# Scan decays from PSUM to SBUF in a fused mamba, SSM and experts kernel, and what the freed banks are given to

## The chip, the cores and the metric

The kernel runs on one core of a Trainium2 chip. The metric is device time in microseconds. Engines: PE (TensorE, matrix products), DVE (VectorE), ACT (ScalarE), POOL (GpSimd) and SP (SyncE, which here issues the DMAs). SBUF is the on-chip memory of 128 partitions; PSUM is the memory of eight banks that PE writes to. All numbers are float32.

## The reference

Eight sequences of 512 tokens with 256 features pass through two layers. Each layer is a mixer and a set of experts, each followed by a residual sum and a layer norm. Cut to what matters:

```python
# layer 0 mixer (mamba): 512 channels, 16 states
delta = softplus(dt_lo @ dt_w + dt_b)
def step(h, inp):
    d_t, B_t, C_t, x_t = inp
    dA = exp(d_t[..., None] * A)                  # decay: varies with the token
    h = h * dA + d_t[..., None] * B_t[:, None, :] * x_t[..., None]
    return h, sum(h * C_t[:, None, :], axis=-1)
...
# layer 1 mixer (SSM): 256 channels, 16 states
sigA = sigmoid(A)                                  # decay: one constant per channel and state
def step(h, inp):
    x_t, d_t = inp
    h = h * sigA + x_t[:, :, None] * d_t[:, None, :]
    return h, h.sum(axis=1) @ C_w.T + D_param * x_t
...
# layer 0 experts: a shared one, and 4 of 16 routed; layer 1 experts: 2 of 8 routed
```

## The kernel before

The program works sequence by sequence. `MIXERS` lists 16 mixers, eight of mamba ("m") and eight of SSM ("s"). A mixer is cut into pieces: projections, units of the scan, norms, routing, scatter and gather of the rows for the experts. The experts' work is cut into steps ("f", one `Sub` each). `merged()` puts both lists into one order by a table of costs, once, when the program is built. Every engine walks this same `ORDER` and does its share of each piece; semaphores hold the engines to each other, and an engine never takes a later piece first.

A *unit* is 128 channels by two states by 512 tokens. A mamba mixer has 32 units, an SSM mixer 16. For one unit:

- POOL (`scan_input`, L748) writes the scan's input, u times B, for both states into `ub`, a ring of four units in SBUF.
- ACT (`decays`) writes the decays, one state at a time, into the two PSUM banks `da0` and `da1`: for mamba exp(delta times A) (L838), for SSM a constant column copied 512 times (L842). It waits on `bank_free` for the state two before.
- DVE (`scan`): for mamba a `tensor_tensor_scan` of `da` with `ub` into `da` (L1059), a wait for its own result, then the product of `da` with the row C in SBUF into `ub` (L1063), and that twice. For SSM one scan per state, from `da` and `ub` into `ub` (L1057).
- POOL (`add_pair`, L756) adds the two states of a mamba unit; PE (`sum_states`) sums units into the bank `y_ps` by a matmul with the identity (L1304), or for SSM with a column of ones (L1312). Only then is the slot in `ub` free.

The eight PSUM banks are two for `da`, one each for `y_ps`, `mix` and `o_ps`, and three for the experts' gate/up products (`gu_ps`). All projections, transposes and router products of the mixers go through `mix`: PE fills it (`fill` waits until its last use has been drained) and DVE or ACT drains it. L1009 and L1014 are the convolution, which reads `mix` four times; L1222 ends the mixer's silu and reads `front_t` twice. L1204 adds an expert's row `gat` to `r`.

For an expert step, PE fills a bank of `gu_ps` (L1450 shared, L1457 routed), ACT takes the tanh (L858), DVE gates in two instructions (L1026, L1033), PE turns the result (L1426) for routed ones, ACT copies it, and PE multiplies it into `o_ps`. Scatters (L790) and gathers (L806) of rows are indirect DMAs that POOL issues.

The two instructions of the mamba unit, as DVE has them:

```python
link(nc.vector.tensor_tensor_scan(da[j][:], da[j][:], x, 0.0, ALU.mult, ALU.add))
...
nc.vector.tensor_tensor(x, da[j][:], rows["c"][:, slot, j], ALU.mult).then_inc(bank_free, 1)
```

## Time and profile before

| | |
|---|---|
| median of 3 runs | 3686.34 us (3684.25 to 3689.5) |
| the profiled execution | 3696.3 us |
| its span, first to last instruction | 3694.5 us |
| mean granted PE clock | 0.829 of full speed |
| busy | PE 2633.4 us, DVE 2281.7, POOL 1635.5, ACT 1261.8 |

The profile is of one execution. Its page gives busy time by engine, groups of instructions by line of the program, and a chain of waits followed back from the last instruction. In a group's row, `out<-in` are the program's tiles, then partitions by elements, the count, the busy time, the mean of one instruction in ns, and the idle time of the engine just before them with what ended it. A timeline row is one instruction: its start, its length, its engine and line. A window row sums the instructions in a stretch. Lengths of POOL instructions are rough.

### The profile page before, as it was taken

The page shows a single profiled execution, that of the slowest core. Times are in us where ns is not written, and L with a number is a line of the kernel's source. Part 1 is how long each engine was busy: PE and PEld are TensorE (multiplying, and loading weights), DVE is VectorE, ACT ScalarE, POOL GpSimd, SP SyncE. Part 2 cuts the span into 40 slices and gives each one's busy share as a digit, 9 for nine tenths or more (in the row PEclk, how much of TensorE's full clock was granted, in tenths as well). Part 3 has the DMA queues.
Part 4 walks back from the last instruction along what each step waited for, and adds up shares of the span by engine and source line. Part 5 has one row for each costly group of instructions (what it writes and reads, how often), then busy time and mean ns, then how long its engine had stood idle before and what let it go on. Part 6 is the DMA issues. An engine that isn't in the chain of part 4 may idle for free.

```text
span 3694.5 us, 33044 instructions
## 1 busy us (share of the span) xinstructions
PE 2633.4 (71%) x8218; PEld 1428.9 (39%) x8218; DVE 2281.7 (62%) x3764; ACT 1261.8 (34%) x2468; POOL 1635.5 (44%) x1063
## 2 busy tenths in 40 slices
PE   3555675654677657877757688857778869797876
PEld 1124343322445424453424433533435333343544
DVE  4977558774557775686697645677555545545232
ACT  2242243241244332442433234334332434423222
POOL 2755346455345454453465542465443253433010
PEclk6567886866888878898878898879989879988898
DMA  8122552113556324685542354665645566666576
GB/s 281 52 75 82 182 174 69 64 51 125 182 175 196 111 66 149 202 263 171 181 136 98 129 181 141 222 200 187 224 164 177 176 193 212 209 225 228 185 266 221
DMA packets 318043, 611.99 MB, mean 166 GB/s; under 512 B 35360, under 2 KB 163488, under 8 KB 317728
## 3 DMA queue, kind: packets, MB, share of 16 engines
q1 hardware_dynamic: 299424, 559.53, 46.7%
q0 software_dynamic: 18432, 50.36, 4.1%
q8 instruction: 70, 1.15, 0.1%
q14 instruction: 117, 0.96, 0.1%
HBM read 509.08 MB, written 100.66 MB: 165 GB/s over the span
## 4 chain that ended last, share of the span: by engine, by line
PE 33%; DVE 21%; issue 15%; DMA 10%; POOL 9%; ACT 3%; SPq 2%; DVEq 0%; POOLq 0%; ACTq 0%
PE gu_ps L1457 8%; DVE da L1059 7%; PE o_ps L1477 4%; DMA gu_w<-gu_in 4%; POOL ub L748 4%; PE mix L1293 4%; PE y_ps L1312 4%; POOL xs_dram L790 3%; PE gu_ps L1450 3%; DVE ub L1063 2%; PE y_ps L1304 2%; DVE r L1204 2%; DMA ys_dram<-yo 2%; POOL gat L806 2%; PE gu_ps L1426 1%
## 5 line engine op out<-in xcount | busy, mean ns | idle before, releaser
L748 POOL TENSOR_TENSOR ub<-u_buf,b_rows 128x1024 f32<-128x1024 f32 x256 | 605.1, 2364 | 566.0 <-PE y_ps L1304 416.8
L1457 PE MATMUL gu_ps<-gu_w,tx 128*128 128x352 f32 (+1 forms) x1604 | 725.9, 579 | 48.9 <-DMA gu_w<-gu_in 48.1
L1059 DVE TENSOR_TENSOR_SCAN da<-da,ub 128x512 f32<-128x512 f32 x512 | 625.6, 1222 | 134.6 <-ACT da L838 92.4
L1304 PE MATMUL y_ps<-ub,par 128*128 128x512 f32 x512 | 365.0, 814 | 446.8 <-POOL ub L756 237.7
L838 ACT ACTIVATE da<-delta,par 128x512 f32<-128x512 f32 x512 | 345.5, 691 | 467.3 <-DVE ub L1063 466.8
L756 POOL TENSOR_TENSOR ub<-ub 128x512 f32<-128x512 f32 x256 | 326.7, 1276 | 347.3 <-DVE ub L1063 346.9
L1477 PE MATMUL o_ps<-dn_w,tx 88*128 88x256 f32 (+1 forms) x1604 | 440.4, 399 | 51.5 <-issue 49.5
L1026 DVE SCALAR_TENSOR_TENSOR tanh_f<-tanh_f,gu_ps 128x256 f32<-128x256 f32 (+1 forms) x497 | 188.4, 379 | 464.6 <-ACT tanh_f L858 463.5
L865 ACT COPY tx<-gu_ps 128x512 f32<-128x512 f32 (+1 forms) x426 | 218.4, 513 | 591.4 <-PE gu_ps L1434 380.1
L1477 PEld LDWEIGHTS o_ps<-dn_w,tx 88*128 88x128 f32 (+1 forms) x1604 | 317.3, 201 | 236.9 <-issue 183.1
L1457 PEld LDWEIGHTS gu_ps<-gu_w,tx 128*128 128x128 f32 x1604 | 304.1, 211 | 221.0 <-issue 125.0
L1057 DVE TENSOR_TENSOR_SCAN ub<-da,ub 128x512 f32<-128x512 f32 x256 | 297.6, 1205 | 113.8 <-ACT da L842 96.6
L1063 DVE TENSOR_TENSOR ub<-da,c_rows 128x512 f32<-128x512 f32 x512 | 353.6, 691 | 22.2 <-DMA c_rows<-bc_dram 4.7
L1304 PEld LDWEIGHTS y_ps<-ub,par 128*128 128x128 f32 x512 | 110.1, 243 | 608.5 <-POOL ub L756 203.7
L806 POOL DMA_INDIRECT gat<-ys_dram,slots x192 | 184.3, 960 | 324.3 <-DMA ys_dram<-yo 188.9
L1426 PE MATMUL gu_ps<-par,h 128*88 128x128 f32 (+1 forms) x802 | 171.6, 298 | 200.9 <-DVE h L1033 200.9
L858 ACT ACTIVATE tanh_f<-gu_ps 128x256 f32<-128x256 f32 (+1 forms) x497 | 178.1, 359 | 359.8 <-PE gu_ps L1450 222.1
L1312 PE MATMUL y_ps<-ub,par 128*16 128x512 f32 x512 | 266.4, 652 | 18.8 <-DVE ub L1057 18.8
L790 POOL DMA_INDIRECT xs_dram<-xg,slots x192 | 187.1, 975 | 209.1 <-DVE slots L1195 156.6
L1426 PEld LDWEIGHTS gu_ps<-par,h 128*88 128x88 f32 (+1 forms) x802 | 97.4, 140 | 404.8 <-issue 387.5
L851 ACT COPY yo<-o_ps 128x256 f32<-128x256 f32 x302 | 111.9, 371 | 398.0 <-PE o_ps L1477 256.4
L1450 PE MATMUL gu_ps<-xgT,gu_w 128*128 128x256 f32 x768 | 194.7, 404 | 49.2 <-DMA gu_w<-sgu_in 41.2
(137 smaller groups left out, 3133.4 us busy)
## 6 DMA issues: line engine op xcount, KB each, us to landing
dn_w<-dn_in SPq DMA_DIRECT2D x401, 256.0 KB, 3.5
gu_w<-gu_in SPq DMA_DIRECT2D x198, 512.0 KB, 5.1
gu_w<-gu_in SPq DMA_DIRECT2D x203, 352.0 KB, 4.3
xs<-xs_dram SPq DMA_DIRECT2D x302, 128.0 KB, 3.5
ys_dram<-yo SPq DMA_DIRECT2D x302, 128.0 KB, 3.3
b_rows<-bc_dram SPq DMA_DIRECT2D x64, 512.0 KB, 5.5
c_rows<-bc_dram SPq DMA_DIRECT2D x64, 512.0 KB, 5.8
gu_w<-sgu_in SPq DMA_DIRECT2D x48, 512.0 KB, 4.2
```

What stands on the lines that cost most here:

```text
L748: nc.gpsimd.tensor_tensor(ub[:, v % UNIT_RING], src.to_broadcast([P, 2, L]), rows[what][:, slot], ALU.mult).then_inc(bx_done, 1)
L756: nc.gpsimd.tensor_tensor(x[:, 0], x[:, 0], x[:, 1], ALU.add).then_inc(paired, 1)
L790: nc.gpsimd.indirect_dma_start(xs_dram[layer][g % 2], bass.IndirectOffsetOnAxis(ap=slots[layer][:, g, at:at + 1], axis=0), xg[:, MIXER_NO[ ...
L838: nc.scalar.activation(da[j][:], delta[:, c], ACT.Exp, scale=neg_a[:, c, s:s + 1]).then_inc(da_done, 1)
L1059: link(nc.vector.tensor_tensor_scan(da[j][:], da[j][:], x, 0.0, ALU.mult, ALU.add))
L1063: nc.vector.tensor_tensor(x, da[j][:], rows["c"][:, slot, j], ALU.mult).then_inc(bank_free, 1)
L1304: nc.tensor.matmul(y_ps[:], ident, ub[:, v % UNIT_RING, 0], start=(k % 4 == 0), stop=(k % 4 == 3)).then_inc(reduced, 1)
L1312: nc.tensor.matmul(y_ps[0:NST, :], onecol[:, NST - 1 - st:2 * NST - 1 - st], ub[:, v % UNIT_RING, j], start=(k == 0 and j == 0), stop=(k = ...
L1426: last = nc.tensor.transpose(bank[0:n, j * P:(j + 1) * P], h[:, no % H_RING, j * n:(j + 1) * n], ident)
L1450: last = nc.tensor.matmul(bank[:, which * D:(which + 1) * D], w[:, lo:lo + P], xgT[:, k, s.n * D:(s.n + 1) * D], start=(k == 0), stop=(k = ...
L1457: last = nc.tensor.matmul(bank[:, 0:n], tx[:, (first - 2) % TX_RING, 1, k], w[:, k * n:(k + 1) * n], start=(k == 0), stop=(k == KD - 1))
L1477: last = nc.tensor.matmul(o_ps[:, 0:D], tx[0:rows_n, (i - 1) % TX_RING, 0, j], w[0:rows_n, j * D:(j + 1) * D], start=(s.first and j == 0), ...
```

## The change

- `da` is a tensor in SBUF, a ring of two units of two states. ACT writes both states of a unit with the exponential, the second from element 1 on; element 0 of the second state is set to zero once, by POOL, at the start.
- A mamba unit is one scan of 1024 elements over both states; the zero makes the second state start afresh. It works in place in `ub`, signals `scanned`, and one product of 1024 with the rows C follows, in place too, which signals `unit_done`.
- ACT waits for the scan of the unit two before, not for a product.
- SSM scans read the decay column in SBUF directly, repeated by a stride of zero. ACT does nothing for them.
- The two PSUM banks go to a second `mix` bank, with a drain semaphore each, and a fourth bank of `gu_ps`. Where the single bank implied a wait, PE now states it.
- The memory in SBUF that is set aside for the descriptors of POOL's DMAs is 8192 bytes per partition.

```diff
-UNIT_RING, GU_RING, DN_RING, XS_RING, YO_RING, H_RING, TX_RING, BANKS = 4, 3, 3, 6, 3, 3, 3, 3
+UNIT_RING, GU_RING, DN_RING, XS_RING, YO_RING, H_RING, TX_RING, BANKS = 4, 3, 3, 6, 3, 3, 3, 4
+MIX_BANKS, DA_RING = 2, 2
...
+        da = sb("da", [P, DA_RING, 2, L])
...
-        da = [ps(f"da{i}") for i in range(2)]
-        y_ps, mix, o_ps = ps("y_ps"), ps("mix"), ps("o_ps")
+        y_ps, o_ps = ps("y_ps"), ps("o_ps")
+        mix_ps = [ps(f"mix{i}") for i in range(MIX_BANKS)]
         gu_ps = [ps(f"gu_ps{i}") for i in range(BANKS)]
...
+        def mix_at(p):
+            return mix_ps[MIX[p] % MIX_BANKS]
+
+        def drained(p):
+
+            return mix_drained[MIX[p] % MIX_BANKS]
+
+        def uses(p):
+
+            return MIX[p] // MIX_BANKS + 1
...
+            nc.gpsimd.memset(da[:, :, 1, 0:1], 0.0)
...
-                pool.wait_ge(bank_free, units_scanned(v))
+                pool.wait_ge(unit_done, v + 1)
...
-            def decays(kind, b, k):
-                v = UNIT[kind, b, k]
-                if kind == "m":
-                    act.wait_ge(delta_done, 2 * MAMBA_NO[b] + 1 + (k // 4 == CB - 1))
+            def decays(b, k):
+
+
+                m = mamba_unit(b, k)
+                act.wait_ge(delta_done, 2 * MAMBA_NO[b] + 1 + (k // 4 == CB - 1))
+                act.wait_ge(scanned, max(m - DA_RING + 1, 0))
+                c = (k // 4) % 4
                 for j in range(2):
-                    n = state_bank(v, j)
-                    act.wait_ge(bank_free, max(n - 1, 0))
-                    if kind == "m":
-                        c, s = (k // 4) % 4, 8 * (k // 16) + 2 * (k % 4) + j
-                        nc.scalar.activation(da[j][:], delta[:, c], ACT.Exp,
-                                             scale=neg_a[:, c, s:s + 1]).then_inc(da_done, 1)
-                    else:
-                        c, s = k % 2, 2 * (k // 2) + j
-                        nc.scalar.copy(da[j][:], decay[:, c, s:s + 1].to_broadcast([P, L])).then_inc(da_done, 1)
+                    s = 8 * (k // 16) + 2 * (k % 4) + j
+                    nc.scalar.activation(da[:, m % DA_RING, j, j:], delta[:, c, j:], ACT.Exp,
+                                         scale=neg_a[:, c, s:s + 1]).then_inc(da_done, 1)
...
-                    decays("m", p[1], p[2])
-                elif name == "su" and p[2] < US:
-                    decays("s", p[1], p[2])
+                    decays(p[1], p[2])
...
-            def scan(kind, b, k):
-                v = UNIT[kind, b, k]
+            def scan(b, k):
+                v, m = UNIT["m", b, k], mamba_unit(b, k)
+                x = ub[:, v % UNIT_RING]
+                dve.wait_ge(da_done, 2 * (m + 1))
+                dve.wait_ge(bx_done, v + 1)
+                nc.vector.tensor_tensor_scan(flat(x), flat(da[:, m % DA_RING]), flat(x), 0.0, ALU.mult,
+                                             ALU.add).then_inc(scanned, 1)
+                dve.wait_ge(scanned, m + 1)
+                half, slot = k // 16, k % 4
+                dve.wait_ge(rows_loaded["c", slot], 16 * ROWS_NO["rows", ("m", b), half, "c", slot])
+                nc.vector.tensor_tensor(x, x, rows["c"][:, slot], ALU.mult).then_inc(unit_done, 1)
+
+            def scan_ssm(b, k):
+                v = UNIT["s", b, k]
+                dve.wait_ge(bx_done, v + 1)
                 for j in range(2):
-                    n = state_bank(v, j)
-                    dve.wait_ge(da_done, n + 1)
-                    if j == 0:
-                        dve.wait_ge(bx_done, v + 1)
-                    x = ub[:, v % UNIT_RING, j]
-                    if kind == "s":
-                        nc.vector.tensor_tensor_scan(x, da[j][:], x, 0.0, ALU.mult, ALU.add).then_inc(bank_free, 1)
-                        continue
-                    link(nc.vector.tensor_tensor_scan(da[j][:], da[j][:], x, 0.0, ALU.mult, ALU.add))
-                    half, slot = k // 16, k % 4
-                    if j == 0:
-                        dve.wait_ge(rows_loaded["c", slot], 16 * ROWS_NO["rows", ("m", b), half, "c", slot])
-                    nc.vector.tensor_tensor(x, da[j][:], rows["c"][:, slot, j], ALU.mult).then_inc(bank_free, 1)
+                    x, s = ub[:, v % UNIT_RING, j], 2 * (k // 2) + j
+                    last = nc.vector.tensor_tensor_scan(x, decay[:, k % 2, s:s + 1].to_broadcast([P, L]), x, 0.0,
+                                                        ALU.mult, ALU.add)
+                last.then_inc(unit_done, 1)
...
-                pe.wait_ge(mix_drained, MIX[p])
-
-            def project(w, lo, src, blocks, rows_n=P):
+                pe.wait_ge(drained(p), MIX[p] // MIX_BANKS)
+
+            def project(mix, w, lo, src, blocks, rows_n=P):
...
+                    pe.wait_ge(drained(("xpj", p[1])), uses(("xpj", p[1])))
...
+                    pe.wait_ge(drained(turned_rows), uses(turned_rows))
...
+                    pe.wait_ge(drained(("xp", b, KD - 1)), uses(("xp", b, KD - 1)))
...
+                    pe.wait_ge(drained(("cy", b, KD - 1)), uses(("cy", b, KD - 1)))
...
-    nc = bacc.Bacc("TRN2", target_bir_lowering=False, num_devices=1)
+    nc = bacc.Bacc("TRN2", target_bir_lowering=False, num_devices=1, dynamic_dma_scratch_size=8192)
```

In all other places `mix` becomes `mix_at(p)` and `mix_drained` becomes `drained(p)` with `uses(p)`, with no other effect.

`ORDER` and its costs are the same. What changes on an engine is which instructions stand in a piece. DVE, first mamba mixer, before, around the drain of `y_ps` (L1072; `da0` and `da1` are PSUM banks):

```order
L1059 SCALAR_TENSOR_TENSOR da0<-da0,ub 128x512 [waits bx_done,da_done]
L1063 TENSOR_TENSOR ub<-da0,c_rows 128x512 [waits c_loaded1,dve_step]
L1059 SCALAR_TENSOR_TENSOR da1<-da1,ub 128x512 [waits da_done]
L1063 TENSOR_TENSOR ub<-da1,c_rows 128x512 [waits dve_step]
L1072 SCALAR_TENSOR_TENSOR y<-xc,par,y_ps 128x512 [waits reduced]
```

The same place now (`da` and `ub` both in SBUF):

```order
L1064 SCALAR_TENSOR_TENSOR ub<-da,ub 128x1024 [waits bx_done,da_done]
L1069 TENSOR_TENSOR ub<-ub,c_rows 128x1024 [waits c_loaded1,scanned]
L1087 SCALAR_TENSOR_TENSOR y<-xc,par,y_ps 128x512 [waits reduced]
L1064 SCALAR_TENSOR_TENSOR ub<-da,ub 128x1024 [waits bx_done,da_done]
L1069 TENSOR_TENSOR ub<-ub,c_rows 128x1024 [waits c_loaded2,scanned]
```

Four instructions of 512 have become two of 1024, and neither reads PSUM. DVE, start of the first SSM mixer, before:

```order
L1076 TENSOR_TENSOR y_ps<-y,y_ps 128x512 [waits y_drained,reduced]
L1078 TENSOR_TENSOR y<-y_ps,z_g 128x512 [waits mix_drained,dve_step]
L1057 SCALAR_TENSOR_TENSOR ub<-da,ub 128x512 [waits bx_done,da_done]
L1057 SCALAR_TENSOR_TENSOR ub<-da,ub 128x512 [waits da_done]
L1248 TENSOR_TENSOR xg<-xg,mix 128x512 [waits hid_loaded0,mix_filled] x2
```

and now (`par` holds the decay columns, in SBUF):

```order
L1091 TENSOR_TENSOR y_ps<-y,y_ps 128x512 [waits y_drained,reduced]
L1093 TENSOR_TENSOR y<-y_ps,z_g 128x512 [waits mix_drained1,dve_step]
L1076 SCALAR_TENSOR_TENSOR ub<-par,ub 128x512 [waits bx_done]
L1076 SCALAR_TENSOR_TENSOR ub<-par,ub 128x512
L1268 TENSOR_TENSOR xg<-xg,mix 128x512 [waits hid_loaded0,mix_filled] x2
```

The scans have the same size and place; the wait for ACT (`da_done`) is gone, and the first operand comes from SBUF.

## Rows read from the trace of the kernel before

**Rows 1.** The page: busy time of each engine, and the chain that ended last by engine.

```profile
PE 2633.4 (71%) x8218; PEld 1428.9 (39%) x8218; DVE 2281.7 (62%) x3764; ACT 1261.8 (34%) x2468; POOL 1635.5 (44%) x1063
...
PE 33%; DVE 21%; issue 15%; DMA 10%; POOL 9%; ACT 3%; SPq 2%; DVEq 0%; POOLq 0%; ACTq 0%
```

**Rows 2.** Groups by line and form: count | busy us, mean ns | idle before, and what ended it.

```profile
L1059 DVE TENSOR_TENSOR_SCAN da<-da,ub 128x512 f32<-128x512 f32 x512 | 625.6, 1222 | 134.6 <-ACT da L838 92.4 <-POOL ub L748 41.7
L748 POOL TENSOR_TENSOR ub<-u_buf,b_rows 128x1024 f32<-128x1024 f32 x256 | 605.1, 2364 | 566.0 <-PE y_ps L1304 416.8 <-DMA b_rows<-bc_dram 147.9
L1063 DVE TENSOR_TENSOR ub<-da,c_rows 128x512 f32<-128x512 f32 x512 | 353.6, 691 | 22.2 <-DMA c_rows<-bc_dram 4.7
...
L1057 DVE TENSOR_TENSOR_SCAN ub<-da,ub 128x512 f32<-128x512 f32 x256 | 297.6, 1205 | 113.8 <-ACT da L842 96.6 <-POOL ub L748 16.3
...
L1204 DVE SCALAR_TENSOR_TENSOR r<-gat,wts,r 128x256 f32<-128x256 f32 x192 | 130.1, 680 | 159.7 <-DMA gat<-ys_dram,slots 111.0 <-DMA r<-r_dram 44.0
...
L1033 DVE TENSOR_TENSOR h<-tanh_f,gu_ps 128x256 f32<-128x256 f32 x294 | 123.7, 421 | 14.1 <-PE o_ps L1470 0.5 <-DVE tanh_f L1026 0.4
...
L1222 DVE SCALAR_TENSOR_TENSOR xc<-front_t 128x512 f32<-128x512 f32 x32 | 33.3, 1041 | 0.7 <-ACT front_t L882 0.6
```

**Rows 3.** Timeline of DVE, then of POOL, 119 to 124 us: start, us, engine, line.

```profile
119.94 1.22 DVE L1059 TENSOR_TENSOR_SCAN da<-da,ub 128x512 f32<-128x512 f32 x1
...
123.66 1.22 DVE L1059 TENSOR_TENSOR_SCAN da<-da,ub 128x512 f32<-128x512 f32 x1
...
117.78 2.35 POOL L748 TENSOR_TENSOR ub<-u_buf,b_rows 128x1024 f32<-128x1024 f32 x1
...
121.30 2.35 POOL L748 TENSOR_TENSOR ub<-u_buf,b_rows 128x1024 f32<-128x1024 f32 x1
```

**Rows 4.** Timeline from 309 us and from 1436 us.

```profile
309.35 2.35 POOL L748 TENSOR_TENSOR ub<-u_buf,b_rows 128x1024 f32<-128x1024 f32 x1
...
309.76 1.98 DVE L1170 TENSOR_TENSOR_SCAN binc<-ones_e,nblk 128x16 f32<-128x16 f32 x1
...
1436.54 7.58 DVE L1222 SCALAR_TENSOR_TENSOR xc<-front_t 128x512 f32<-128x512 f32 x1
1436.63 2.35 POOL L748 TENSOR_TENSOR ub<-xp,c_rows 128x1024 f32<-128x1024 f32 x1
...
1441.22 2.34 POOL L748 TENSOR_TENSOR ub<-xp,c_rows 128x1024 f32<-128x1024 f32 x1
```

**Rows 5.** Two lines by themselves: duration in ns, min/median/max.

```profile
L1222 DVE SCALAR_TENSOR_TENSOR xc<-front_t x32: 680/683/7581, 26.6 to 2257.0; 128x512 f32<-128x512 f32 x32
...
L1204 DVE SCALAR_TENSOR_TENSOR r<-gat,wts,r x192: 458/485/5268, 1171.8 to 3685.5; 128x256 f32<-128x256 f32 x192
```

**Rows 6.** Windows, L1059 alone: window, its length, DVE busy (scans), PEclk, DMA share, GB/s.

```profile
72.00:222.50 150.50, 70.85 (x59) 0.60 0.16 58
555.50:630.70 75.20, 36.60 (x30) 0.64 0.12 36
724.70:748.10 23.40, 12.21 (x10) 0.75 0.23 67
1264.60:1333.50 68.90, 36.64 (x30) 0.78 0.19 66
1974.00:2042.90 68.90, 36.66 (x31) 0.78 0.20 66
2512.30:2590.90 78.60, 31.81 (x27) 0.91 0.51 153
261.40:303.00 41.60, 17.09 (x14) 0.59 0.00 0
1926.00:1942.00 16.00, 7.28 (x7) 0.52 0.31 98
```

**Rows 7.** Who waited for whom: us in total, times, longest.

```profile
DVE tanh_f L1026 <- ACT tanh_f L858: 463.5, 208, 12.7
...
DVE front_t L1009 <- PE mix L1293: 115.8, 28, 14.9
```

More of the change, by code:

```diff
@@ L500, in build @@
         hid_loaded = [sem(f"hid_loaded{i}") for i in range(2)]
-        mix_filled, mix_drained = sem("mix_filled"), sem("mix_drained")
+        mix_filled = sem("mix_filled")
+        mix_drained = [sem(f"mix_drained{i}") for i in range(MIX_BANKS)]
         tanh_done, silu_done = sem("tanh_done"), sem("silu_done")
@@ L869, in piece @@
                 name = p[0]
+                mix = mix_at(p) if p in MIX else None
                 if name == "f":
@@ L1109, in route @@
                 if i == 0:
+                    p = ("rt", layer, b, 0)
+                    mix = mix_at(p)
                     width = e if layer else e + 1
@@ L1211, in piece @@
                 name = p[0]
+                mix = mix_at(p) if p in MIX else None
                 if name == "f":
@@ L1314, in sum_states, with turn @@
                                          stop=(k == US - 1 and j == 1)).then_inc(reduced, 1)
-            def turn(src, k):
+            def turn(mix, src, k):
                 for t in range(TT):
@@ L1323, in piece @@
                 name = p[0]
+                mix = mix_at(p) if p in MIX else None
                 if name == "f":
@@ L1330, in piece @@
                     pe.wait_ge(x_loaded[no % 2], 16 * (no // 2 + 1))
-                    project(w_in, m * P, [x_in[:, no % 2, k] for k in range(KD)], KD).then_inc(mix_filled, 1)
+                    project(mix, w_in, m * P, [x_in[:, no % 2, k] for k in range(KD)], KD).then_inc(mix_filled, 1)
                 elif name == "xpj":
@@ L1335, in piece @@
                     pe.wait_ge(silu_done, MAMBA_NO[b] * CB + CB)
-                    project(w_x, 0, [xc[:, k] for k in range(CB)], CB, XD).then_inc(mix_filled, 1)
+                    project(mix, w_x, 0, [xc[:, k] for k in range(CB)], CB, XD).then_inc(mix_filled, 1)
                 elif name == "dt":
@@ L1348, in piece @@
                     fill(p)
-                    project(w_in, DI + c * P, [x_in[:, MAMBA_NO[b] % 2, k] for k in range(KD)], KD).then_inc(mix_filled, 1)
+                    project(mix, w_in, DI + c * P, [x_in[:, MAMBA_NO[b] % 2, k] for k in range(KD)], KD).then_inc(mix_filled, 1)
                 elif name == "out":
@@ L1392, in piece @@
                     if m == 0:
-                        pe.wait_ge(mix_drained, MIX["ctr", b, KD - 1] + 1)
-                    project(w_pin, m * P, [x2T[:, b % 2, k] for k in range(KD)], KD).then_inc(mix_filled, 1)
+                        pe.wait_ge(drained(("ctr", b, KD - 1)), uses(("ctr", b, KD - 1)))
+                    project(mix, w_pin, m * P, [x2T[:, b % 2, k] for k in range(KD)], KD).then_inc(mix_filled, 1)
                 elif name == "sdl":
```

81 lines of the change are left out of this document (42 added, 39 removed).

## The prediction

> **What bounds the kernel now.** I read the page's busy times and its chain first, then the groups by line and form, then the timeline of one dense stretch, then every instruction of VectorE that reads two SBUF tensors, and last the windows in which units of the scan follow each other closely.
>
> No engine is full. PE is busy 71% of the span, DVE 62%, POOL 44%, ACT 34%; the chain of waits is spread over PE 33%, DVE 21% and POOL 9% [rows 1]. So the bound changes by stage, and the question is which stages are DVE's.
>
> A mamba unit is two states. DVE runs a scan of 1222 ns and a multiplication of 691 ns for each; POOL makes the unit's input in 2364 ns and, in an instruction of its own, adds the two states [rows 2]. In a dense stretch two scans of the same place in neighbouring units start at 119.94 and 123.66, so DVE takes 3.72 us a unit; POOL starts two inputs at 117.78 and 121.30, 3.52 us apart, with one addition between them [rows 3]. DVE and POOL are thus both nearly full there, side by side. That side by side is what I examine.
>
> DVE and POOL do not always run side by side in this trace. A DVE scan of 16 elements (some 0.18 us at 151 ns and 2.1 ns an element, an estimate from L1059 and the fixed part worked out below) started at 309.76 while POOL's input of 309.35 was running, and ended at 311.74, just behind POOL's end at 311.70. The line L1222, 0.68 us alone, took 7.58 us at 1436.54: POOL ran three inputs back to back from 1436.63 to 1443.56 [rows 4]. What these two have in common, and the scans of rows 3 have not, is that both inputs of the DVE instruction lie in SBUF. L1222 reads front_t twice; the scans and multiplications of a mamba unit read one operand from the PSUM bank da. The ordinary price of the collision shows in the means: L1222 has a median of 683 ns and a mean of 1041, L1204 a median of 485 and a mean of 680, and both read two SBUF tensors; L1063 (one from PSUM) has a mean of 691 ns, its solo time [rows 2, 5]. The Trainium skill, page "SBUF — State Buffer", section "Who interferes with whom", states that a VectorE instruction with two SBUF inputs and a GpSimd instruction that reads SBUF exclude each other for a whole instruction; by that rule the price below is a floor for dense work, and rows 4 agree.
>
> **The change, part by part.**
>
> *Decays into SBUF.* Now the scan (L1064 of the new file) reads da and ub, the multiplication (L1069) ub and c_rows, the SSM scan (L1076) the decay column and ub: two SBUF inputs each. All 256 units of mamba and 128 of SSM pass from instructions that run beside POOL to ones that do not. POOL's L748 and L756 read two SBUF operands as before.
>
> A mamba unit then costs DVE time plus POOL time. DVE: the fixed part of an instruction is 151 ns, from 421 ns at 256 elements (L1033) and 691 at 512 (L1063) [rows 2]. A scan of 1024 is 2 x 1222 - 151 = 2293 ns, a multiplication 2 x 691 - 151 = 1231, together 3.52 us. POOL: 3.52 us, its spacing in rows 3. Sum 7.0 us, against 3.72 today. Nothing of it can hide behind its counterpart; POOL's part can hide behind DVE's other work and its idle time.
>
> *Dense stretches.* I look for stretches whose units follow each other in less than 7.0 us. Six large ones [rows 6] hold 29, 15, 5, 15, 15 and 13 units (half of the scans counted) in 150.5, 75.2, 23.4, 68.9, 68.9 and 78.6 us. 92 x 7.0 = 644 less 465.5 gives **+178 us**. Ten small ones of 3 to 7 units, the first and the last of them in rows 6, hold 40 units and add **+64**. Sum **+243**. This lets POOL use all of DVE's other work and idle time there. Bounds: about +120, if the units beside a stretch take up half of it (the ring has four units, so work can shift by some); with none of the idle time used each of the 132 units pays 3.5 - 0.3 = 3.2 us, +422. I take +243, which needs no credit for either.
>
> *Elsewhere.* 124 mamba units with two instructions each and 256 SSM scans meet POOL by chance. The nearest rows are the means above their medians: 0.36 us for L1222, 0.20 for L1204 [rows 2, 5]; I take 0.3. Mamba: 124 x 2 x 0.3 = 74. SSM: 256 x 0.3 = 77, of which half, since PE has the most work in those stages. **+113**. Bounds: 0 if PE covers it all, and rival B's figure.
>
> *One scan for two.* Two fixed parts of 151 ns go per unit, 0.30 us. In dense stretches the 7.0 already has it; for the other 124 units **-37**. A source in SBUF instead of PSUM changes 691 ns into 683 [rows 2, 5], some 8 ns: nothing. The Trainium skill, page "VectorE: DVE Perf Modes", section "The TRN2 errata — SBUF-src ops pay a fixed extra latency per instruction", has a fixed part of 58 cycles for SBUF and 120 for PSUM at 0.96 GHz, 65 ns; by that estimate 512 instructions would give back 33 us more, which the rows do not bear out.
>
> *Decays two units deep, and none copied for SSM.* ACT no longer waits for the multiplication of the state two before, and L842 goes. DVE waits 92.4 us for L838 and 96.6 for L842 in all [rows 2]. These waits lie outside the dense stretches. Bounds -189 and 0; I take a third, as DVE holds 21% of the chain but over 60% of the busy time, **-60**. ACT's own time is idle anyway at 34%.
>
> *Second mix bank, fourth gate/up bank.* PE may fill the next projection while DVE drains the last. DVE waits 115.8 us for PE at L1009, but mostly for the matmuls themselves [rows 7]. For the gate/up banks: PE turns h of sub i-1 (L1426) ahead of filling sub i+1, so the routed experts wait for the gating of i-1 with three banks or four; only shared ones gain a step. **-20**, bounds -100 and 0. The new waits on PE (dt for xpj, rt for tr, sdl for xp, so for cy) say what the single bank implied: nothing.
>
> *Half the descriptor memory for POOL's DMAs.* L790 and L806 are 384 instructions. Nothing in the rows shows them waiting for descriptors; I cost it at nothing, and at up to +30 if some 0.08 us came on each.
>
> Sum: 243 + 113 - 37 - 60 - 20 = +239. The profiled execution took 3696.3 us (span 3694.5), 10.0 above the median of 3686.3; so 3696.3 + 239 - 10 = **3925 us**, +6.5%.
>
> **Rivals.**
>
> *A, faster: the collisions find room.* What decides is the wait per mamba unit. POOL is idle 56% of the span, and DVE waits 463.5 us at L1026 for ACT alone [rows 7]; if POOL's work slid into such gaps the waits would be small, and merging (256 x 0.30 = 77), the decays (60) and the banks (20) would remain: 3696.3 - 157 - 10 = 3529. It takes over if the waits stay under 157 us, 0.6 us a unit. Against it: where units are dense, DVE has no such gap: 3.72 us a unit is hardly less than its four instructions (2 x 1222 + 2 x 691 ns = 3.83, their ends overlapping the next starts) [rows 2, 3]. Chance 0.08.
>
> *B, much slower: what is queued behind a blocked scan.* Gate work (L1026, then L1033) stands behind the scans in DVE's order, and PE's transposes L1426 behind it. POOL can hold DVE for several instructions in a row, 7.58 us in rows 4. If each unit outside the dense stretches waits half of POOL's part: 124 x 1.76 = 218, and 128 SSM units x 1.18 = 151. With 243 that is 612, less 37 and 60: 3696.3 + 515 - 10 = 4201. For it: DVE has 464 us of waits at L1026 already, so the loop through the experts is sensitive. Against it: that same wait absorbs lateness where ACT or PE is late anyway. Chance 0.25.
>
> *C, about as now:* the dense stretches lose, and PE-bound stages behind them, which start with more experts' work finished, give it back: 3690. Against it: the experts' place in every engine's order is fixed, and PE can run ahead by the banks only. Chance 0.05.
>
> *D, the collision does not hold for these forms* (a scan so long, or a broadcast column as operand). Then A's time. The scan in rows 4 reads a constant and was blocked, so I give it 0.02.
>
> **How the numbers follow.** Forecast 0.60, A and D 0.10, B 0.25, C 0.05. The forecast's own range, from its bounds (dense +120 to +422, the rest moving little), is 3790 to 4110. The full range must leave out no more than 0.2: A and D's 0.10 at the bottom and the worst of B at the top, so 3760 to 4260. A change under 0.2%, 7 us, is what a measurement of this kernel could not tell from none. Faster 0.10, same 0.03 (most of C), slower 0.87.
>
> **What would show it.** In the new profile: the scan of 1024 has a mean well above 2293 ns, 3.5 us or more, in dense stretches the unit's pace is about 7.0 us instead of 3.72, and DVE's busy time rises by several hundred us though it does less. POOL's L748 or L756 (L761, L769 in the new file) lengthen too. ACT falls by about the 144 us of L842. Dense windows grow most. Wrong: a mean of the scan near 2.3 us; or dense pace near 3.5 us; or a mean above 3.5 and a time near the old one (then C).

## The result, and the profile after

The changed kernel takes 3942.6 us (median of 4 runs, 3937.3 to 3965.6) against 3685.3: slower, ratio 1.0716, 95% interval 1.0676 to 1.0756. The profiled execution took 3965.6 us, span 3963.7, which is 23 us above the median and the slowest of the four; the comparisons below between traces carry that much. The kernel before has medians of 3685 to 3692 us in the measurements of this document, so a difference of medians from two of them carries some us as well.

The page of the changed kernel: busy time by engine, then the chain by engine.

```profile
PE 2653.1 (67%) x8218; PEld 1454.0 (37%) x8218; DVE 2711.3 (68%) x3252; ACT 1118.6 (28%) x2212; POOL 2046.7 (52%) x1064
...
PE 25%; DVE 24%; issue 21%; POOL 13%; DMA 9%; ACT 3%; SPq 2%; DVEq 0%; POOLq 0%; ACTq 0%
```

DVE executes 512 instructions fewer and is busy 2711 us instead of 2282; POOL has one instruction more and is busy 2047 us instead of 1636 [rows 1]. Neither got new work. PE's granted clock fell from 0.829 to 0.805 in the mean, but its busy time grew by 20 us only (2633.4 to 2653.1), so the clock is not what costs 257 us. The chain has moved from PE (33 to 25%) to DVE (21 to 24%) and POOL (9 to 13%).

The groups that answer to [rows 2]. L761 and L769 are POOL's input and addition (L748 and L756 before), L1064 and L1069 the scan and the product of 1024, L1076 the SSM scan.

```profile
L761 POOL TENSOR_TENSOR ub<-u_buf,b_rows 128x1024 f32<-128x1024 f32 x256 | 769.1, 3005 | 471.2 <-PE y_ps L1324 322.1 <-DMA b_rows<-bc_dram 147.9
L1064 DVE TENSOR_TENSOR_SCAN ub<-da,ub 128x1024 f32<-128x1024 f32 x256 | 740.1, 2891 | 143.2 <-ACT da L851 83.9 <-POOL ub L761 58.9
L1069 DVE TENSOR_TENSOR ub<-ub,c_rows 128x1024 f32<-128x1024 f32 x256 | 539.2, 2106 | 10.0 <-DMA c_rows<-bc_dram 1.2
L769 POOL TENSOR_TENSOR ub<-ub 128x512 f32<-128x512 f32 x256 | 470.9, 1839 | 379.0 <-DVE ub L1069 379.0
...
L1076 DVE TENSOR_TENSOR_SCAN ub<-par,ub 128x512 f32<-128x512 f32 x256 | 388.4, 1562 | 34.7 <-POOL ub L761 34.6
```

The scan has a mean of 2891 ns where two scans of 512 less one fixed part give 2293, the product 2106 instead of 1231, the SSM scan 1562 instead of 1205. POOL's input has gone from 2364 to 3005 ns, its addition from 1276 to 1839. The excess sits in the records of both engines: as the next rows show, each counts the time that it stood started and blocked.

A dense stretch of the changed kernel, in order of time (start, us, engine, line):

```profile
96.42 2.24 POOL L769 TENSOR_TENSOR ub<-ub 128x512 f32<-128x512 f32 x1
97.46 3.34 DVE L1064 TENSOR_TENSOR_SCAN ub<-da,ub 128x1024 f32<-128x1024 f32 x1
98.62 4.32 POOL L761 TENSOR_TENSOR ub<-u_buf,b_rows 128x1024 f32<-128x1024 f32 x1
...
100.84 3.19 DVE L1069 TENSOR_TENSOR ub<-ub,c_rows 128x1024 f32<-128x1024 f32 x1
...
102.91 2.24 POOL L769 TENSOR_TENSOR ub<-ub 128x512 f32<-128x512 f32 x1
103.95 3.35 DVE L1064 TENSOR_TENSOR_SCAN ub<-da,ub 128x1024 f32<-128x1024 f32 x1
```

This is one unit, 97.46 to 103.95, 6.49 us, where [rows 3] had 3.72. Read it as a relay. POOL's addition of 96.42 ends at 98.66, and the scan that started at 97.46 can run; it ends at 100.80. POOL's input had started at 98.62 and now runs; it ends at 102.94. The product had started at 100.84 and ends at 104.03. POOL's addition had started at 102.91, and so on. At every moment one of the two engines does work and the other stands.

The six windows of [rows 6], the same units in the changed kernel:

```profile
72.70:269.60 196.90, 90.11 (x30) 0.58 0.12 41
637.50:742.50 105.00, 43.88 (x16) 0.61 0.10 34
827.70:857.60 29.90, 16.58 (x5) 0.58 0.09 31
1421.70:1517.40 95.70, 50.52 (x16) 0.67 0.13 46
2183.30:2279.00 95.70, 51.70 (x16) 0.66 0.13 46
2765.60:2855.40 89.80, 35.68 (x14) 0.87 0.46 134
```

Each window runs from the start of its first unit to the start of the unit behind its last; the counts in brackets include scans that reach in from beside it. They hold the same 92 units in 613.0 us; it was 465.5. Growth 147.5 us. The 40 units of the ten small stretches of the prediction grew from 215.9 to 265.1 us, by 49. The rest of the trace grew too, from 3013 to 3086 us, by 73.

### The profile page after: what moved, and what is told of

It is laid out like the page before. It is cut to its first block, busy times and chain, and to the rows that moved or that the text cites. A ratio compares the mean times of both kernels' runs of the same rounds, so it can differ in the third digit from the quotient of the medians.

```text
span 3963.7 us, 32223 instructions
## 1 busy us (share of the span) xinstructions
PE 2653.1 (67%) x8218; PEld 1454.0 (37%) x8218; DVE 2711.3 (68%) x3252; ACT 1118.6 (28%) x2212; POOL 2046.7 (52%) x1064
## 4 chain that ended last, share of the span: by engine, by line
PE 25%; DVE 24%; issue 21%; POOL 13%; DMA 9%; ACT 3%; SPq 2%; DVEq 0%; POOLq 0%; ACTq 0%
DVE ub L1064 10%; PE gu_ps L1483 7%; POOL ub L761 5%; DMA gu_w<-gu_in 4%; PE o_ps L1503 4%; POOL xs_dram L803 4%; PE y_ps L1332 2%; PE mix L1313 2%; POOL ub L769 2%; DVE r L1223 2%; PE gu_ps L1476 2%; POOL gat L819 2%; PE y_ps L1324 2%; DVE ub L1069 2%; DVE ub L1076 1%
## 5 line engine op out<-in xcount | busy, mean ns | idle before, releaser
L761 POOL TENSOR_TENSOR ub<-u_buf,b_rows 128x1024 f32<-128x1024 f32 x256 | 769.1, 3005 | 471.2 <-PE y_ps L1324 322.1
L1064 DVE TENSOR_TENSOR_SCAN ub<-da,ub 128x1024 f32<-128x1024 f32 x256 | 740.1, 2891 | 143.2 <-ACT da L851 83.9
L1483 PE MATMUL gu_ps<-gu_w,tx 128*128 128x352 f32 (+1 forms) x1604 | 751.7, 597 | 63.7 <-DMA gu_w<-gu_in 62.2
L769 POOL TENSOR_TENSOR ub<-ub 128x512 f32<-128x512 f32 x256 | 470.9, 1839 | 379.0 <-DVE ub L1069 379.0
L1069 DVE TENSOR_TENSOR ub<-ub,c_rows 128x1024 f32<-128x1024 f32 x256 | 539.2, 2106 | 10.0 <-DMA c_rows<-bc_dram 1.2
L851 ACT ACTIVATE da<-delta,par 128x512 f32<-128x512 f32 (+1 forms) x512 | 338.4, 715 | 309.3 <-DVE ub L1064 309.2
L1076 DVE TENSOR_TENSOR_SCAN ub<-par,ub 128x512 f32<-128x512 f32 x256 | 388.4, 1562 | 34.7 <-POOL ub L761 34.6
L819 POOL DMA_INDIRECT gat<-ys_dram,slots x192 | 212.2, 1105 | 309.7 <-DMA ys_dram<-yo 189.1
L803 POOL DMA_INDIRECT xs_dram<-xg,slots x192 | 214.3, 1116 | 205.9 <-DVE slots L1214 153.7
L1332 PE MATMUL y_ps<-ub,par 128*16 128x512 f32 x512 | 258.0, 634 | 29.5 <-DVE ub L1076 29.4
L1223 DVE SCALAR_TENSOR_TENSOR r<-gat,wts,r 128x256 f32<-128x256 f32 x192 | 156.2, 815 | 175.2 <-DMA gat<-ys_dram,slots 116.8
```

The source lines that it names most:

```text
L761: nc.gpsimd.tensor_tensor(ub[:, v % UNIT_RING], src.to_broadcast([P, 2, L]), rows[what][:, slot], ALU.mult).then_inc(bx_done, 1)
L769: nc.gpsimd.tensor_tensor(x[:, 0], x[:, 0], x[:, 1], ALU.add).then_inc(paired, 1)
L803: nc.gpsimd.indirect_dma_start(xs_dram[layer][g % 2], bass.IndirectOffsetOnAxis(ap=slots[layer][:, g, at:at + 1], axis=0), xg[:, MIXER_NO[ ...
L819: nc.gpsimd.indirect_dma_start(gat[:, n % 2, k, :], None, ys_dram[layer][g], bass.IndirectOffsetOnAxis(ap=slots[layer][:, g, at:at + 1], a ...
L851: nc.scalar.activation(da[:, m % DA_RING, j, j:], delta[:, c, j:], ACT.Exp, scale=neg_a[:, c, s:s + 1]).then_inc(da_done, 1)
L1064: nc.vector.tensor_tensor_scan(flat(x), flat(da[:, m % DA_RING]), flat(x), 0.0, ALU.mult, ALU.add).then_inc(scanned, 1)
```

## Experiments

Theory L: a DVE instruction with two inputs in SBUF and a POOL instruction that reads SBUF exclude each other, and this is the whole loss. Rivals: S, the longer instructions in place hold things back; D, POOL waits for descriptor memory; and, on the side of the gains, which part of the change gives time back. Ratios are to the kernel before on the same chip.

| run | what it is | median us | ratio (95%) |
|---|---|---|---|
| b_place | before, `da` in SBUF, and 8192 bytes for descriptors to make room | 4148.5 | 1.1249 (1.1207 to 1.1291) |
| b_prod_sbuf | before, only the product with two SBUF inputs | 3876.6 | 1.0506 (1.0489 to 1.0524) |
| b_scratch | before, 8192 bytes for descriptors | 3686.6 | 1.0002 (0.9980 to 1.0024) |
| a_split | change, two scans and products of 512 | 4020.8 | 1.0894 (1.0843 to 1.0945) |
| a_banks3 | change, one mix bank, three gate/up | 4059.1 | 1.0987 (1.0937 to 1.1038) |
| a_gu3 | change, three gate/up banks | 3948.8 | 1.0724 (1.0681 to 1.0767) |
| b_memset | before, POOL's unit work reads nothing | 3534.9 | 0.9591 (0.9558 to 0.9623) |
| a_memset | change, the same | 3421.9 | 0.9275 (0.9237 to 0.9312) |
| a_memset_b3 | a_memset with a_banks3's banks | 3530.7 | 0.9563 (0.9544 to 0.9582) |
| b_ssm_psum | before, SSM decay column in PSUM | 3675.1 | 0.9971 (0.9949 to 0.9993) |
| b_ssm_sbuf | before, SSM decay column in SBUF | 3726.6 | 1.0092 (1.0071 to 1.0114) |
| b_pe_add | b_ssm_psum, PE sums the two states | 3681.0 | 0.9975 (0.9961 to 0.9990) |

**Where the decays lie (b_place).** Beside the line below, the run has the smaller descriptor memory, which b_scratch tries alone.

```diff
-        da = [ps(f"da{i}") for i in range(2)]
+        da = [sb(f"da{i}", [P, L]) for i in range(2)]
```

> The kernel before, with nothing changed but where da0 and da1 lie: two tiles of 512 in SBUF in place of two PSUM banks (and 8192 bytes for descriptors, to make room). Scans and products stay at 512, decays one state at a time, one mix bank, three gate/up banks. Theory L (a DVE instruction with two SBUF inputs and a POOL instruction exclude each other): this alone brings the whole loss. A dense unit costs DVE 3.83 plus POOL 3.52 less some overlap, so its pace goes from 3.72 to about 7 us; the time is that of the change, 3943, plus what the change's other parts gave back, 0 to 117 us: 3943 to 4060. Means of L1059 and L1063 rise from 1222 and 691 ns to 1.5 us or more and to 1.0 or more. Theory S (the loss is in the longer instructions: a scan of 1024 in place holds back the product and POOL's addition until both states are done): 3685, pace 3.72, means unchanged.

The kernel before becomes 460 us slower, more than by the whole change, and b_scratch (below) gives the descriptor memory no part in it. Its scan and product, by line, with the shapes of before:

```profile
L1059 DVE TENSOR_TENSOR_SCAN da<-da,ub 128x512 f32<-128x512 f32 x512 | 867.8, 1695 | 114.4 <-ACT da L838 77.6 <-POOL ub L748 36.5
...
L1063 DVE TENSOR_TENSOR ub<-da,c_rows 128x512 f32<-128x512 f32 x512 | 577.8, 1129 | 20.7 <-DMA c_rows<-bc_dram 3.1
```

1222 ns became 1695 and 691 became 1129. Its dense stretch, DVE alone:

```profile
89.92 3.36 DVE L1059 TENSOR_TENSOR_SCAN da<-da,ub 128x512 f32<-128x512 f32 x1
93.31 0.69 DVE L1063 TENSOR_TENSOR ub<-da,c_rows 128x512 f32<-128x512 f32 x1
93.92 1.22 DVE L1059 TENSOR_TENSOR_SCAN da<-da,ub 128x512 f32<-128x512 f32 x1
95.17 1.57 DVE L1063 TENSOR_TENSOR ub<-da,c_rows 128x512 f32<-128x512 f32 x1
96.67 3.36 DVE L1059 TENSOR_TENSOR_SCAN da<-da,ub 128x512 f32<-128x512 f32 x1
```

A unit takes 6.75 us (89.92 to 96.67) with scans of 512. Theory S is out: no instruction is longer by design here. The time lies 88 us above the end of the range that I gave it, so the parts that give back are worth more than I had: 206 us (4148.5 less 3942.6) instead of up to 117.

**The descriptor memory, alone (b_scratch).**

```diff
-    nc = bacc.Bacc("TRN2", target_bir_lowering=False, num_devices=1)
+    nc = bacc.Bacc("TRN2", target_bir_lowering=False, num_devices=1, dynamic_dma_scratch_size=8192)
```

> The kernel before with 8192 bytes per partition for the descriptors of POOL's DMAs, as in the change, and nothing else. Theory L, and my sum: 3685, within 7 us. Rival D (POOL waits for free descriptors, which would explain that L803 and L819 take 1116 and 1105 ns after the change, 975 and 960 before): 3700 to 3720, with L790 and L806 at 1.1 us.

No difference. Its indirect DMAs, scatter and gather:

```profile
L790 POOL DMA_INDIRECT xs_dram<-xg,slots x192 | 187.0, 974 | 204.9 <-DVE slots L1195 152.7 <-issue 52.0
L806 POOL DMA_INDIRECT gat<-ys_dram,slots x192 | 184.4, 960 | 324.7 <-DMA ys_dram<-yo 189.5 <-DVE r L1204 69.9 <-issue 64.2
```

974 and 960 ns, as before. The 1116 and 1105 ns in the changed kernel are not the memory's doing; they come back below.

**The length of the instructions (a_split).**

```diff
+                for j in range(2):
+                    nc.vector.tensor_tensor_scan(x[:, j], da[:, m % DA_RING, j], x[:, j], 0.0, ALU.mult,
+                                                 ALU.add).then_inc(scanned, 1)
+                    dve.wait_ge(scanned, 2 * m + j + 1)
...
+                    last = nc.vector.tensor_tensor(x[:, j], x[:, j], rows["c"][:, slot, j], ALU.mult)
```

> The changed kernel with two scans and two products of 512 in a mamba unit in place of one and one of 1024. Theory L: two fixed parts of 151 ns more in each unit of DVE time, all of it on the path in the 132 dense units and some of it elsewhere: 40 to 77 us, 3983 to 4020; dense pace up from 6.5 to 7.1 us to about 7. Theory S (long instructions hold things back): faster than the change, under 3930, since POOL finds four openings a unit in place of two, and waits for half as long.

78 us slower than the change by medians, 66 by the ratios, at the end of theory L's range (77), against S. In the traces the 132 units of the dense stretches take 934 us instead of 878, so most of the difference lies there. Groups of its scan and product:

```profile
L1066 DVE TENSOR_TENSOR_SCAN ub<-da,ub 128x512 f32<-128x512 f32 x512 | 866.9, 1693 | 114.7 <-ACT da L851 78.0 <-POOL ub L761 36.5
...
L1071 DVE TENSOR_TENSOR ub<-ub,c_rows 128x512 f32<-128x512 f32 x512 | 590.1, 1153 | 19.3 <-DMA c_rows<-bc_dram 1.7
```

Together 1693 + 1153 ns, twice, 5.69 us a unit, against 2891 + 2106 = 5.00. So merging is a gain while the collisions last.

**The banks (a_banks3, a_gu3).** The edits are the two constants.

```diff
-UNIT_RING, GU_RING, DN_RING, XS_RING, YO_RING, H_RING, TX_RING, BANKS = 4, 3, 3, 6, 3, 3, 3, 4
-MIX_BANKS, DA_RING = 2, 2
+UNIT_RING, GU_RING, DN_RING, XS_RING, YO_RING, H_RING, TX_RING, BANKS = 4, 3, 3, 6, 3, 3, 3, 3
+MIX_BANKS, DA_RING = 1, 2
```

> The changed kernel with one mix bank and three gate/up banks, as before it; the two freed PSUM banks stay empty. My sum put these banks at a gain of 20 us with bounds 0 and 100: 3963. Rival K (now that DVE is late, the fourth gate/up bank is what keeps PE going): 4000 or more. If they give nothing: 3943.

Giving up both costs 116 us by medians, 100 by the ratios, far from my 20. Who waited for whom in a_banks3 (us in total, times, longest), only PE before it may fill `mix`:

```profile
PE mix L1313 <- DVE z_g L1260: 29.7, 11, 7.4
...
PE mix L1313 <- DVE front_t L1025: 19.9, 8, 3.9
...
PE mix L1362 <- ACT delta L911: 13.6, 10, 1.4
...
PE mix L1379 <- DVE xg L1268: 10.8, 8, 3.1
...
PE mix L1428 <- DVE xp L1281: 9.9, 8, 3.2
```

The same view of the changed kernel, and how long DVE waits for PE at the convolution:

```profile
DVE front_t L1020 <- PE mix L1313: 80.1, 10, 14.0
...
PE mix L1313 <- DVE front_t L1025: 5.0, 4, 1.6
...
PE mix L1362 <- ACT delta L911: 0.5, 1, 0.5
```

These waits of PE for a drain, 29.7, 19.9, 13.6, 10.8 and 9.9 us in one bank's kernel, are gone or at 5.0 and 0.5. Others stay: L1339, where PE needs `xg` itself (DVE, L1114), has 29.4 us with one bank and 30.4 with two. Over all rows in which PE waits for an engine before it writes `mix`, the sum is 181 us with one bank, 84 with two, and 160 in the kernel before. Whether it is the mix bank or the gate/up bank, a_gu3 tells (`BANKS` back to 3, `MIX_BANKS` left at 2):

> The changed kernel with three gate/up banks and two mix banks. a_banks3 gave up 116 us for both banks, where my sum had 20. Theory M (the mix bank is what gives it: PE fills the next projection while DVE, late, drains the last, and PE's later pieces in the fixed order move up with it): 3943 to 3965. Theory G (the fourth gate/up bank gives it): 4030 to 4060.

3949, theory M. The fourth gate/up bank is worth 6 us, which the intervals do not tell from nothing; the mix bank is worth the difference to a_banks3, 110 us by medians, 97 by the ratios.

**POOL without reads (b_memset, a_memset).** In both kernels POOL's two instructions of a unit become memsets of their outputs; the scan's input and the sum of the states are left out.

```diff
-                nc.gpsimd.tensor_tensor(ub[:, v % UNIT_RING], src.to_broadcast([P, 2, L]), rows[what][:, slot],
-                                        ALU.mult).then_inc(bx_done, 1)
+                nc.gpsimd.memset(ub[:, v % UNIT_RING], 0.0).then_inc(bx_done, 1)
...
-                nc.gpsimd.tensor_tensor(x[:, 0], x[:, 0], x[:, 1], ALU.add).then_inc(paired, 1)
+                nc.gpsimd.memset(x[:, 0], 0.0).then_inc(paired, 1)
```

> The kernel before, with POOL's two instructions of a unit (the input at L748 and the addition at L756) replaced by memsets of the same outputs; it leaves out the scan's input and the sum of the two states. A memset reads nothing from SBUF and is shorter (2048 elements took 1.8 us, so 1024 some 0.95). It is the base for a_memset. POOL is not what limits the dense stretches before, so both theories: 3685 down to 3550, dense pace still 3.72.

> The changed kernel with the same two replacements. Theory L: POOL reads nothing, nothing is excluded, and what is left of the change is its gains (merged instructions, no waits for decays, more banks): 40 to 240 us below b_memset, mean of the scan of 1024 at 2.29 us and of the product at 1.23, dense pace 3.4 to 3.5 us. Theory S (length and order of DVE's instructions, or a source in SBUF, cost the time): above b_memset by 100 us or more, as 3943 is above 3685.

b_memset is 154 us faster than the kernel before, 15 us more than my range has: POOL's length counts even where nothing collides. The pair decides. With POOL's tensor reads gone the change is 113 us *faster* than its base, where it was 257 us slower. Groups of a_memset: scan and product of 1024, and the gather.

```profile
L1063 DVE TENSOR_TENSOR_SCAN ub<-da,ub 128x1024 f32<-128x1024 f32 x256 | 585.1, 2285 | 154.6 <-ACT da L850 113.2 <-POOL ub L761 41.0
...
L1068 DVE TENSOR_TENSOR ub<-ub,c_rows 128x1024 f32<-128x1024 f32 x256 | 319.8, 1249 | 8.8
...
L818 POOL DMA_INDIRECT gat<-ys_dram,slots x192 | 213.5, 1112 | 318.9 <-DMA ys_dram<-yo 190.5 <-DVE r L1222 64.5 <-issue 63.9
```

And its dense stretch:

```profile
84.40 2.28 DVE L1063 TENSOR_TENSOR_SCAN ub<-da,ub 128x1024 f32<-128x1024 f32 x1
...
85.01 0.95 POOL L761 MEMSET ub<- 128x1024 f32 x1
...
86.72 1.23 DVE L1068 TENSOR_TENSOR ub<-ub,c_rows 128x1024 f32<-128x1024 f32 x1
...
87.86 2.28 DVE L1063 TENSOR_TENSOR_SCAN ub<-da,ub 128x1024 f32<-128x1024 f32 x1
```

The scan takes its 2.28 us while POOL's memset of 85.01 writes beside it, the product 1.23, and a unit takes 3.46 us (84.40 to 87.86): the pace that the change would have had. The SSM scans, which here too read the column in SBUF, take 1210 ns on average. From the two pairs, collisions cost the change about 257 + 113 = 370 us, if the shorter POOL of the memset kernels bears on both members of a pair alike; that was not tried apart. The four traces divide it: the dense stretches account for 218 us (681 to 878 against 652 to 631), all the rest for 156 (3013 to 3086 against 2881 to 2797). The Trainium skill, page "SBUF — State Buffer", section "Who interferes with whom", says that a DVE instruction with two SBUF inputs contends with a GpSimd one that reads SBUF and not with one that only writes it; this pair agrees.

**Is the mix bank's gain a by-product of the collisions (a_memset_b3)?** a_memset with the constants of a_banks3.

> a_memset (3422) with one mix bank and three gate/up banks. Theory P (the second mix bank saves PE's waits for a drained bank, whatever POOL does): 110 us more, as between the changed kernel and a_banks3, so 3510 to 3540, near b_memset's 3535. Theory Q (the second bank is worth 116 us only because DVE is late from its collisions with POOL): 3430 to 3460.

Theory P: 109 us, as with collisions. And a_memset_b3 (3531) is level with b_memset (3535). So without collisions the merged scan, the decays two units deep and the SSM scans without ACT are together worth 4 us by medians, 10 by the ratios; the second mix bank is nearly all that the change gains there. Whether it would gain as much in the kernel before itself, where POOL has its full work and nothing collides, was not tried: a bank would have to come from elsewhere.

**SSM scans (b_ssm_sbuf, b_ssm_psum).** Both are the kernel before without L842. The first reads the column in SBUF, as the change does; the second copies the 32 columns into `da0` once per SSM mixer and reads them there.

```diff
-nc.vector.tensor_tensor_scan(x, da[j][:], x, 0.0, ALU.mult, ALU.add)
+nc.vector.tensor_tensor_scan(x, decay[:, k % 2, s:s + 1].to_broadcast([P, L]), x, 0.0, ALU.mult, ALU.add)
...
+nc.vector.tensor_tensor_scan(x, da[0][:, s:s + 1].to_broadcast([P, L]), x, 0.0, ALU.mult, ALU.add)
```

> The kernel before, with the SSM decays not copied 512 wide: ACT copies the 32 decay columns into the bank da0 once per SSM mixer, and the scans read a column there, repeated, so that one operand stays in PSUM. Mamba as before. It takes the change's gain for SSM without its cost. DVE waited 96.6 us for L842 and ACT spent 144 us in it. Theory L: scans stay at 1205 ns whatever POOL does, 3630 to 3685. If a column of PSUM repeated by a stride of zero were blocked like one of SBUF, the mean would be 1.4 us or more.

> The kernel before, with the SSM scans reading the decay column in SBUF, as in the change, and mamba as before. The pair of b_ssm_psum (3675), which differs only in where the column lies. Theory L: scans at 1.5 to 1.6 us on average (1562 ns in the changed kernel, 1204 in b_ssm_psum), 256 x 0.36 = 92 us of blocked time, of which PE hides a part: 3700 to 3765. If a column repeated by a stride of zero does not collide: 3675, scans at 1204 ns.

The scans of b_ssm_sbuf, by form:

```profile
L1061 DVE TENSOR_TENSOR_SCAN ub<-par,ub 128x512 f32<-128x512 f32 x256 | 397.4, 1596 | 34.2 <-POOL ub L752 34.2
```

and those of b_ssm_psum:

```profile
L1068 DVE TENSOR_TENSOR_SCAN ub<-da,ub 128x512 f32<-128x512 f32 x256 | 296.8, 1204 | 34.1 <-POOL ub L753 28.9 <-ACT da L926 5.1
```

392 ns a scan, 100 us in all, between two places of one column; 52 us of it reach the end by medians, 45 by the ratios. A column repeated by a stride of zero collides like a whole tensor. Freed of that, the part is a small gain: 3675, ratio 0.9971, just clear of 1. The wait for ACT, 96.6 us before, is gone from the first row and at 5.1 in the second.

**A law for the price (b_prod_sbuf).** The scan writes into `ub`, and only the product has two SBUF inputs.

```diff
-                    link(nc.vector.tensor_tensor_scan(da[j][:], da[j][:], x, 0.0, ALU.mult, ALU.add))
+                    link(nc.vector.tensor_tensor_scan(x, da[j][:], x, 0.0, ALU.mult, ALU.add))
...
-                    nc.vector.tensor_tensor(x, da[j][:], rows["c"][:, slot, j], ALU.mult).then_inc(bank_free, 1)
+                    nc.vector.tensor_tensor(x, x, rows["c"][:, slot, j], ALU.mult).then_inc(bank_free, 1)
```

> The kernel before, with the mamba scan writing its result into ub and the product reading it there: the scan keeps one operand in PSUM, the product has both in SBUF. Same instructions, sizes and order. Theory L gives a law for the dense pace: POOL's 3.5 us can run beside the scans (2 x 1.22) but not beside the products (2 x 0.69), so a unit takes 3.5 + 1.4 = 4.9 us at most, between 3.72 and the 6.8 to 7.2 of b_place; and the means of the products rise while those of the scans stay at 1222. Time 3720 to 3850 (b_place lost 460 with all 3.8 us colliding). Rival: the dense pace stays at 3.72, if short products slip in between.

Its two groups:

```profile
L1059 DVE TENSOR_TENSOR_SCAN ub<-da,ub 128x512 f32<-128x512 f32 x512 | 621.3, 1213 | 117.9 <-ACT da L838 89.2 <-POOL ub L748 28.3
L1063 DVE TENSOR_TENSOR ub<-ub,c_rows 128x512 f32<-128x512 f32 x512 | 599.8, 1172 | 20.7 <-DMA c_rows<-bc_dram 3.1
```

The scans keep 1213 ns, the products rise from 691 to 1172. Its dense stretch, DVE:

```profile
87.45 1.58 DVE L1063 TENSOR_TENSOR ub<-ub,c_rows 128x512 f32<-128x512 f32 x1
88.96 1.21 DVE L1059 TENSOR_TENSOR_SCAN ub<-da,ub 128x512 f32<-128x512 f32 x1
90.20 0.72 DVE L1063 TENSOR_TENSOR ub<-ub,c_rows 128x512 f32<-128x512 f32 x1
90.85 1.21 DVE L1059 TENSOR_TENSOR_SCAN ub<-da,ub 128x512 f32<-128x512 f32 x1
92.09 1.58 DVE L1063 TENSOR_TENSOR ub<-ub,c_rows 128x512 f32<-128x512 f32 x1
```

A unit takes 4.64 us (87.45 to 92.09), under the 4.9 of the law: one product in two waits for POOL (1.58 us), the other finds POOL nearly done (0.72). At 3877 us the kernel is 27 us above my range. The average product waits 0.48 us, and 512 of them make 246 us, of which 184 reach the end. In the traces the dense stretches grew by 112 of them (681 to 793) and the rest by 67: products meet POOL's instructions outside dense stretches too.

**A candidate to beat both (b_pe_add).** b_ssm_psum with POOL's addition taken to PE.

```diff
-                    pe.wait_ge(paired, PAIRED[kind, b, k] + 1)
-                    nc.tensor.matmul(y_ps[:], ident, ub[:, v % UNIT_RING, 0], start=(k % 4 == 0),
-                                     stop=(k % 4 == 3)).then_inc(reduced, 1)
+                    pe.wait_ge(bank_free, units_scanned(v))
+                    for j in range(2):
+                        last = nc.tensor.matmul(y_ps[:], ident, ub[:, v % UNIT_RING, j],
+                                                start=(k % 4 == 0 and j == 0), stop=(k % 4 == 3 and j == 1))
+                    last.then_inc(reduced, 1)
```

> A candidate to beat both: b_ssm_psum, and PE sums both states of a mamba unit with two matmuls in place of POOL's addition at L756 and one matmul. POOL loses 327 us of work and one step goes from the way between a product and the slot's release. b_memset, with a short POOL, took 3535, but it kept one matmul. PE gets 256 matmuls of 0.8 us more, 208 us at 71% busy. If POOL's step was what mattered: 3560 to 3640. If PE's new work is on the path: 3680 to 3800.

3681, at the near end of the second case: no better than b_ssm_psum (3675). Its busy times, and its sums over states:

```profile
PE 2796.6 (76%) x8730; PEld 1510.5 (41%) x8730; DVE 2244.7 (61%) x3764; ACT 1128.8 (31%) x2220; POOL 1318.6 (36%) x807
```

```profile
L1315 PE MATMUL y_ps<-ub,par 128*128 128x512 f32 x1024 | 594.3, 719 | 336.5 <-DVE y L1082 141.7 <-DVE y L1088 140.3 <-DVE ub L1073 54.4
```

PE took 229 us more for them (594.3 after 365.0 in the kernel before) and POOL is busy 317 us less in all. POOL's freed time became waiting: its input waits 935.8 us for PE at L1315, where in b_ssm_psum it waits 407.7 for PE at that place. That PE's new work takes back what the shorter way through POOL gives is the likely reading; it was not tried apart. No version that does the whole work beats the kernel before by more than 0.3%.

## Why the prediction was right, and where its steps were off

The forecast was 3925 us, on the mechanism that was found; 3943 was measured. That nearness is partly luck: several terms of the sum were off, and they cancel.

- *The mechanism* was right, and b_place, b_prod_sbuf, the memset pair and the SSM pair each show it from another side. Most of the marks that I named are there: the scan's mean is above 2293 ns, DVE is busy longer with less to do, POOL's instructions are longer, ACT is 143 us lower (1261.8 to 1118.6), and the dense stretches grow most. One missed in size: I wanted a mean of 3.5 us or more for the scan, and it is 2.89 over all and 3.34 in the dense rows above.
- *Dense stretches, +243.* Measured +197 in the same 132 units: 147.5 in the six windows (I had 178) and 49 in the ten small ones (I had 64). The step that was off is the pace: 6.49 us, not 7.0. Each instruction starts while the other engine works, and the rows fit a part of its fixed time passing in the wait: 1.09 us from POOL's end at 102.94 to the product's at 104.03, not 1.23. So the sum of both engines' times, which I had called a floor for dense work, is not one.
- *Collisions elsewhere, +113.* Too small. Of some 370 us of collisions the four traces put about 156 outside the dense stretches (above). I took 0.3 us for each instruction from L1222 and L1204, which meet POOL rarely; L1064 exceeds its solo time by 0.60 us on average over all units, L1069 by 0.88, L1076 by 0.36. For SSM alone I had 39 us, and the pair shows 45 to 52. Rival B had the right sign here, though not the size: 218 + 151. (Its sum also leaves out the 20 us of the banks that A counts; with them it is 4181, not 4201.)
- *Second mix bank and fourth gate/up bank, -20.* This term missed by the most. The gate/up bank is worth nothing that shows, as argued. The mix bank is worth 97 to 110 us, and both banks 109 without collisions. I looked at what DVE waits for at L1009, where the matmuls themselves fill most of the wait (80.1 us are left of 115.8 even with two banks). I should have summed what PE waits for before it may fill: 160 us in the kernel before, of which some 96 went with the second bank (181 to 84).
- *One scan for two, -37 elsewhere.* In a_split the whole of it is 66 to 78 us, dense and elsewhere; my 151 ns twice for 256 units is 77. The whole is right, but the traces have 55 us of it in the dense stretches, where 0.30 us for 132 units is 40; what is left for elsewhere is less than 37, and they cannot say how much less. Without collisions it is worth next to nothing, which I did not foresee.
- *Decays two units deep and no copies, -60.* Too large. The copies' part is 11 to 14 us (b_ssm_psum), and these two with the merged scan together give 4 to 10 us without collisions. With collisions, an estimate: from b_place to the change it is 206 us, less 116 for the banks and 78 for merging, which leaves 11 (31 by the ratios). It takes the parts as additive; depth was not tried apart. Depth did not do what I took it for: DVE's wait for ACT at the mamba scan was 92.4 us (L1059) and is 83.9 (L1064). The wait at L842, 96.6 us, did go, and most of it was slack, as b_ssm_psum shows.
- *Descriptor memory, nothing.* Right.
- *The price of PSUM as a source.* I took 8 ns from the rows. The Trainium skill, page "VectorE: DVE Perf Modes", section "The TRN2 errata — SBUF-src ops pay a fixed extra latency per instruction", gives 58 cycles for SBUF and 120 for PSUM, which at its 0.96 GHz would be 65 ns an instruction, an estimate. The undisturbed scan of 1024 from SBUF in a_memset has a mean of 2285 ns, 8 ns under the 2293 worked out from scans with a PSUM operand, and the product 1249, 18 over its 1231: the measurement decides for the small number.

Together, outside the dense stretches the sum had -4 us (113 - 37 - 60 - 20), and the trace grew by 73; inside it had 243, and the trace grew by 197. The two misses have opposite signs, which is the luck in the nearness.

Rival A would have needed waits under 0.6 us a unit; a mamba unit's two instructions alone are 1.48 us over their solo times. Rivals C and D are out: what lies outside the dense stretches grew by 73 us and gave nothing back, the scan of 1024 collides, and so do broadcast columns.

## What to carry to other kernels

Where POOL does tensor work beside DVE, keep one operand of each long DVE instruction in PSUM; moving it to SBUF couples two engines that ran side by side, and the price in dense code is nearly the sum of both engines' times instead of the larger (6.49 us a unit here, from 3.52 and 3.52). Before such a move, look in the trace for any DVE instruction that already has two SBUF inputs and compare its longest with its shortest time. The worth of another buffer is read at the engine that waits to fill it, not at the one that waits for its contents.
